# Up product of a routed expert layer with the weights as the stationary operand, in a one-core graph and mixture-of-experts kernel

**Profile.** How to read it: one execution, slowest core, us unless ns; L and a number is a source line. 1 busy time by engine, 2 the same in 40 slices (tenths; PEclk the granted TensorE clock), 3 DMA queues, 4 the chain that set the end, 5 groups by cost and what they waited for, 6 DMA issues and landing times. The chain is left out here.

```text
span 1207.8 us, 20685 instructions
## 1 busy us (share of the span) xinstructions
PE 624.3 (52%) x3797; PEld 426.0 (35%) x3798; DVE 700.2 (58%) x1976; ACT 498.7 (41%) x1008; POOL 653.7 (54%) x698
## 2 busy tenths in 40 slices
PE   3453122122122131221211579449999999999995
PEld 2331111111111111110101349116666666666673
DVE  4366776876876876555555353945455554554552
ACT  1234443543543544333333245524444444444442
POOL 1027777777777777777775540024444444444442
PEclk9685555555555555555555695559999999999997
DMA  4136777777778777656655366512112222222210
GB/s 157 55 126 216 233 249 275 242 243 277 243 246 279 244 248 241 199 185 202 196 190 183 92 196 284 182 53 34 32 30 41 35 38 40 35 40 40 33 19 1
DMA packets 75694, 179.66 MB, mean 149 GB/s; under 512 B 13568, under 2 KB 42262, under 8 KB 73362
## 3 DMA queue, kind: packets, MB, share of 16 engines
q1 hardware_dynamic: 41762, 105.98, 24.0%
q0 software_dynamic: 32016, 71.11, 22.9%
q10 hardware_dynamic: 1888, 2.27, 0.6%
HBM read 100.97 MB, written 80.24 MB: 150 GB/s over the span
## 5 line engine op out<-in xcount | busy, mean ns | idle before, releaser
L625 POOL DMA_INDIRECT arena<-h_rows,arena x416 | 449.3, 1080 | 127.6 <-issue 99.5
L660 ACT ACTIVATE arena<-arena 128x256 f32<-128x256 f32 x416 | 201.2, 504 | 322.1 <-DMA arena<-h_rows,arena 305.1
L792 DVE SCALAR_TENSOR_TENSOR arena<-arena 128x256 f32<-128x256 f32 x416 | 199.8, 480 | 188.3 <-ACT arena L660 186.1
L1336 POOL DMA_INDIRECT out_dram<-xs x56 | 89.2, 1593 | 159.0 <-ACT xs L1413 158.1
L1505 PE MATMUL ps<-arena,xs 128*128 x1344 | 157.6, 274 | 2.2 <-DVE xs L1445 2.2
L1482 PE MATMUL ps<-arena,xs 128*128 x672 | 156.3, 383 | 3.2 <-DVE xs L1426 0.9
L1505 PEld LDWEIGHTS ps<-arena,xs 128*128 128x128 f16 x1344 | 132.1, 98 | 30.5 <-issue 3.0
L1445 DVE SCALAR_TENSOR_TENSOR xs<-ps,sh,xs 128x512 f16<-128x512 f32 x112 | 78.9, 747 | 86.5 <-ACT xs L1406 86.5
L894 PE MATMUL ps<-ident,wm 128*1 128x128 f32 x32 | 9.4, 396 | 223.2 <-DVE wm L729 223.2
L1397 ACT ACTIVATE xs<-xs 128x512 f32<-128x512 f32 x112 | 70.5, 630 | 112.1 <-DVE xs L1436 111.2
L803 DVE TENSOR_SCALAR arena<-arena 128x128 bf16<-128x128 bf16 x416 | 110.2, 265 | 0.0
(11 more groups left out here) (245 smaller groups left out, 988.2 us busy)
## 6 DMA issues: line engine op xcount, KB each, us to landing
running_max<-arena SPq DMA_DIRECT2D x104, 512.0 KB, 3.4
arena<-in_L_ffn_W_dram SPq DMA_DIRECT2D x16, 1024.0 KB, 6.5
w_parts<-arena SPq DMA_DIRECT2D x8, 1024.0 KB, 10.3
arena<-h_rows,arena POOLq DMA_INDIRECT x416, 3.3
arena<-w_parts SPq DMA_DIRECT2D x1, 5120.0 KB, 28.9
arena<-in_L_ffn_b_dram SPq DMA_DIRECT2D x1, 4096.0 KB, 13.9
ffn_in<-xs SPq DMA_DIRECT2D x1, 3300.0 KB, 11.8
h_rows<-arena SPq DMA_DIRECT2D x25, 128.0 KB, 1.7
```

What stands on the lines that cost most here:

```text
L625: pool.indirect_dma_start(gath[:, s, :], None, h_dram, bass.IndirectOffsetOnAxis(idxg[:, k, s:s + 1], 0), bounds_check=last_h, oob_is_err= ...
L660: act.activation(run[:, k, s, :], gath[:, s, :], ACT.Copy, scale=col(w_e, g * G + s)).then_inc(s_scaled, 1)
L792: dve.scalar_tensor_tensor(out=run[:, k, s, :], in0=before, scalar=col(flag, g * G + s), in1=run[:, k, s, :], op0=ALU.add, op1=ALU.max).th ...
L1336: pool.indirect_dma_start(out, bass.IndirectOffsetOnAxis(back[:, u % 2, 0:1], 0), yw[:, u % 2, :], None, bounds_check=last_tok, oob_is_err ...
```

**Timings so far.**

| before | |
|---|---|
| median of three timed runs | 1210.84 us (1208.68 to 1211.60) |
| span of the profiled execution, first to last instruction | 1207.8 us (its own time isn't listed apart from the three runs) |
| granted TensorE clock, 800 to 900 us / 900 to 1180 us | mostly full / 1.00 |
| busy in 1000 to 1100 us: TensorE, VectorE, ScalarE, GpSimd | 94.0, 53.6, 46.7, 44.8 us |
| VectorE, one call: bias of a half (L1436), low half (L1445), output bias (L1451) | 746, 747, 484 ns |
| ScalarE, one call: gelu (L1397), high half (L1406), weighing (L1413) | 630, 676, 508 ns |
| up products of two tiles that are two rounds apart start at | 1006.44 and 1020.26 us |
| the load of the up bias onto all partitions | 4096 KB, 13.9 us from issue to landing |

**Task.**

```python
def _L0_ffn_ref(x, Wg, bg, W1, b1, W2, b2):
    gate_logits = xf @ Wg + bg
    top_w, top_i = jax.lax.top_k(gate_logits, TOP_K)      # TOP_K = 2
    top_w = jax.nn.softmax(top_w, axis=-1)
    w_dense = jnp.sum(jax.nn.one_hot(top_i, E) * top_w[..., None], axis=1)
    out = jnp.zeros_like(xf)
    for e in range(E):
        h = jax.nn.gelu(xf @ W1[e] + b1[e], approximate=False)
        out = out + w_dense[:, e:e + 1] * (h @ W2[e] + b2[e])
x = x + _L0_ffn_ref(_layernorm(x)[None], ...)[0]
```

**Modification.** The up product takes 128x128 blocks of W1 as the stationary operand and the transposed tokens (128 columns) as the moving one, so the hidden tile comes out with hidden units on the partitions, and its eight transposes are gone. The bias is one value per partition and block: it is read from b1T, made once near the start by one more transpose and a copy, and the load that spread b1 over all partitions is dropped. The product and the split hidden tile have two buffers each in place of one. On VectorE and ScalarE all work on a hidden tile stands in one function, `hidden(n + 1)`, ahead of the output of tile n.

```diff
@@ -202,6 +202,7 @@
         b1_row = sb("b1_row", [NEXP * KH, 1])
+        b1T = sb("b1T", [P, NEXP * KH])
@@ -706,7 +707,8 @@
-                dve.wait_ge(s_bm, 1)
+                dve.wait_ge(s_bm, 2)
+                link(dve.tensor_copy(b1T[:, :], ps[:, 3, 64:64 + NEXP * KH]))
                 link(dve.tensor_reduce(b1max[:, :], ps[:, 3, 0:NEXP * KH].rearrange("p (e c) -> p e c", c=KH), AX.X,
@@ -862,6 +864,8 @@
             def _(pe):
                 pe.wait_ge(s_bd, 1)
                 pe.matmul(ps[:, 3, 0:NEXP * KH], ones[0:NEXP * KH, :], b1_diag[:, :], start=True, stop=True)\
+                  .then_inc(s_bm, 1)
+                pe.transpose(ps[:, 3, 64:64 + NEXP * KH], b1_n[:, :], ident[0:NEXP * KH, 0:NEXP * KH])\
                   .then_inc(s_bm, 1)
@@ -932,7 +936,6 @@
...
-        b1_s = arena[:, B1_AT:B2_AT].rearrange("p (e h) -> p e h", e=NEXP)
@@ -951,7 +954,6 @@
...
-                load(b1_s.rearrange("p e h -> p (e h)"), b1.rearrange("e h -> (e h)").partition_broadcast(P), s_w)
@@ -959,7 +961,7 @@
...
-                sp.wait_ge(s_w, 64)
+                sp.wait_ge(s_w, 48)
@@ -1272,7 +1274,7 @@
...
-        s_gp, s_hh, s_hl = sem("hidden_transposed"), sem("hiddenT_high"), sem("hiddenT_ready")
+        s_hh, s_hl = sem("hidden_high"), sem("hidden_split")
@@ -1301,11 +1303,11 @@
             .rearrange("p (q a c t) -> p q a c t", q=2, a=2, c=KD)
         pre = over_x(HID)
         hid = over_x(HID)
-        hidT = over_x(KH * P, dt=F16).rearrange("p (a c t) -> p a c t", a=2, c=KH)
+        hidT = over_x(2 * KH * P, dt=F16).rearrange("p (q a c t) -> p q a c t", q=2, a=2, c=KH)
         yb = over_x(2, D)
         yw = over_x(2, D)
         assert at_xs[0] <= (NT + 1) * XW
-        XP, HP, GP, YP = (0, 7), 1, 3, 5
+        XP, HP, YP = (0, 7), (1, 3), 5
         HALF = KH // 2
 
         with nc.Block() as block:
@@ -1349,7 +1351,7 @@
 
 
 
-            def pipeline(eng, tokens, turn_round, hidden, output):
+            def pipeline(eng, tokens, hidden, output):
 
 
                 ahead = eng.alloc_register("experts_ahead")
@@ -1360,7 +1362,6 @@
                     e = [(pack >> (3 * j)) & (NEXP - 1) for j in range(RING + 1)]
                     for u in range(RING):
                         n = it * RING + u
-                        turn_round(n, e[u])
                         if not last or u + 2 < RING:
                             tokens(it, n + 2, u + 2)
                         if not last or u + 1 < RING:
@@ -1389,22 +1390,18 @@
                     act.activation(tgT[:, u % 2, 0].rearrange("p c t -> p (c t)"), ps[:, XP[u % 2], 0:D], ACT.Copy,
                                    scale=XSCALE).then_inc(s_xh, 1)
 
-                def gelu(n, q, e):
+                def hidden(n, q, e):
                     for half in range(2):
-                        act.wait_ge(s_pre, 2 * n + half + 1)
+                        act.wait_ge(s_pre, 2 * (n + 1) + half + 1)
+                        act.wait_ge(s_hl, 2 * n + half + 1)
+                        at = slice(half * 512, (half + 1) * 512)
+                        act.activation(hid[:, at], pre[:, at], ACT.Gelu).then_inc(s_gel, 1)
                         if half == 0:
-                            act.wait_ge(s_gp, 2 * n)
-                        act.activation(hid[:, half * 512:(half + 1) * 512], pre[:, half * 512:(half + 1) * 512],
-                                       ACT.Gelu).then_inc(s_gel, 1)
-
-                def high_h(n, e):
-                    for half in range(2):
-                        act.wait_ge(s_gp, 2 * n + half + 1)
-                        if half == 0:
-                            act.wait_ge(s_yp, n)
+                            act.wait_ge(s_yp, n - 1 + CREDIT)
+                        act.wait_ge(s_gel, 2 * n + half + 1)
                         settle(act)
-                        act.activation(hidT[:, 0, half * HALF:half * HALF + HALF, :].rearrange("p c t -> p (c t)"),
-                                       ps[:, GP + half, :], ACT.Copy, scale=col(sh, e)).then_inc(s_hh, 1)
+                        act.activation(hidT[:, q, 0, half * HALF:half * HALF + HALF, :].rearrange("p c t -> p (c t)"),
+                                       hid[:, at], ACT.Copy, scale=col(sh, e)).then_inc(s_hh, 1)
 
                 def weigh(it, n, u, e):
                     act.wait_ge(s_yb, n + 1)
@@ -1414,12 +1411,14 @@
                                    scale=col(tg[:, u], D + e)).then_inc(s_yw, 1)
                 high_x(0, 0, 0)
                 high_x(0, 1, 1)
-                gelu(0, 0, None)
-                pipeline(act, high_x, high_h, gelu, weigh)
+                hidden(0, 0, first_expert(act))
+                pipeline(act, high_x, hidden, weigh)
 
             @block.vector
             def _(dve):
                 dve.sem_inc(s_xe, CREDIT)
+                dve.sem_inc(s_pre, 2)
+                dve.sem_inc(s_hl, 2)
 
                 def low_x(it, n, u):
                     dve.wait_ge(s_xh, n + 1)
@@ -1428,38 +1427,40 @@
                                              in1=tgT[:, u % 2, 0].rearrange("p c t -> p (c t)"),
                                              op0=ALU.mult, op1=ALU.subtract).then_inc(s_xe, 1)
 
-                def bias_h(n, q, e):
+                def hidden(n, q, e):
                     for half in range(2):
                         dve.wait_ge(s_hp, 2 * (n + CREDIT) + half + 1)
                         dve.wait_ge(s_gel, 2 * n)
-                        b = b1_s[:, bass.ds(e, 1), half * 512:(half + 1) * 512].rearrange("p a h -> p (a h)")
-                        dve.scalar_tensor_tensor(out=pre[:, half * 512:(half + 1) * 512], in0=ps[:, HP + half, :],
+                        b = b1T[:, bass.ds(e * KH + half * HALF, HALF)].unsqueeze(2).to_broadcast([P, HALF, P])
+                        at = slice(half * 512, (half + 1) * 512)
+                        dve.scalar_tensor_tensor(out=pre[:, at].rearrange("p (c t) -> p c t", t=P),
+                                                 in0=ps[:, HP[q] + half, :].rearrange("p (c t) -> p c t", t=P),
                                                  scalar=col(k1, e), in1=b, op0=ALU.mult, op1=ALU.add)\
                            .then_inc(s_pre, 1)
-
-                def low_h(n, e):
                     for half in range(2):
                         dve.wait_ge(s_hh, 2 * n + half + 1)
-                        part = [hidT[:, a, half * HALF:half * HALF + HALF, :].rearrange("p c t -> p (c t)")
+                        part = [hidT[:, q, a, half * HALF:half * HALF + HALF, :].rearrange("p c t -> p (c t)")
                                 for a in range(2)]
-                        dve.scalar_tensor_tensor(out=part[1], in0=ps[:, GP + half, :], scalar=col(sh, e),
-                                                 in1=part[0], op0=ALU.mult, op1=ALU.subtract).then_inc(s_hl, 1)
+                        dve.scalar_tensor_tensor(out=part[1], in0=hid[:, half * 512:(half + 1) * 512],
+                                                 scalar=col(sh, e), in1=part[0], op0=ALU.mult, op1=ALU.subtract)\
+                           .then_inc(s_hl, 1)
 
                 def bias_y(it, n, u, e):
-                    dve.wait_ge(s_yp, n + 1)
+                    dve.wait_ge(s_yp, n + 1 + CREDIT)
                     dve.wait_ge(s_yw, n - 1 + CREDIT)
                     dve.scalar_tensor_tensor(out=yb[:, u % 2, :], in0=ps[:, YP + u % 2, 0:D], scalar=col(k2, e),
                                              in1=b2_s[:, bass.ds(e, 1), :].rearrange("p a d -> p (a d)"),
                                              op0=ALU.mult, op1=ALU.add).then_inc(s_yb, 1)
                 low_x(0, 0, 0)
                 low_x(0, 1, 1)
-                bias_h(0, 0, first_expert(dve))
-                pipeline(dve, low_x, low_h, bias_h, bias_y)
+                hidden(0, 0, first_expert(dve))
+                pipeline(dve, low_x, hidden, bias_y)
 
             @block.tensor
             def _(pe):
                 pe.sem_inc(s_xp, RING)
                 pe.sem_inc(s_hp, 2 * CREDIT)
+                pe.sem_inc(s_yp, CREDIT)
 
                 def turn_x(it, n, u):
                     pe.wait_ge(s_xg[u % RING], (it + u // RING) * 16 + 16)
@@ -1476,22 +1477,14 @@
                     pe.wait_ge(s_xe, n + 1 + CREDIT)
                     pe.wait_ge(s_pre, 2 * n)
                     for half in range(2):
-                        for c in range(KD):
-                            for a, b in PASSES:
-                                w = w1_p[:, bass.ds(e, 1), b, c * HID + half * 512:c * HID + (half + 1) * 512]
-                                last = pe.matmul(ps[:, HP + half, :], tgT[:, q, a, c, :],
-                                                 w.rearrange("p a h -> p (a h)"), start=(c + a + b == 0),
-                                                 stop=(c == KD - 1 and (a, b) == PASSES[-1]))
+                        for j in range(half * HALF, half * HALF + HALF):
+                            for c in range(KD):
```

(20 more changed lines are left out.)

**Predicted.** The gather loop, not TensorE, was taken to bound the expert stage: 1210.8 us, plus 11 (0.2 us for about 50 tiles), minus 4 at the ends, about 1218 us; range 1198 to 1244 us.

**Outcome.** Run time went up by 4.5%.

The changed kernel took 1264.8 us (median of 4, 1260.2 to 1279.8) against 1210.42 us before; the ratio is 1.0446, 95% interval 1.0416 to 1.0476. It is slower by 4.5%. The run of 1279.8 us fell in a slower state and is left out of the ratio; the median of the other three is 1261.0 us. The profiled execution took 1260.2 us; its span is 1258.5 us, 50.7 us more than before.

What follows compares the result with a forecast made beforehand.

Steps and rivals of the forecast that it cites:

- TensorE's own work: Expert stage: transposes go (minus about 0.8 us a tile), 48 weight loads hide, 0.1 us added; about 5.7 us a round.
- The gather loop: Expert stage: gather four tiles ahead issued only after this tile's scatter; two rounds, 13.8 us, become 14.1 to 14.3 us.
- The later weighing: VectorE and ScalarE finish the next tile's hidden halves first; this tile's output is weighed 0.3 to 0.5 us later.
- The ends: First and last tile of the expert stage: a transposing step less at each, about 4 us back.
- The load of the bias: Bias load and its removal: said to end nothing that the prediction could see; no time counted for it.
- A lower clock: TensorE: more idle time may drop its granted clock, which lengthens the upper side of the range; no size given.

**Why the prediction was wrong.**

**What decided the outcome.** The up product went from 2.6 to 4.3 us a tile, because TensorE's queue works out 32 block addresses a tile from the expert's number where it had 8, and each delays the load behind it: 124 ns apiece. With every up product reading the blocks of one fixed expert it took 2.68 us at full clock. The up product lies in the loop that ran the stage before (turn, up, down, output bias, weighing, scatter, gather of the tile four ahead, turn), once in two rounds. So two rounds near 1010 us grew from 13.82 to 15.64 us: 1.72 us of that is the up product, 0.1 us the rest. Over the 54 rounds from the second up product to the last the stage grew by 52.0 us, 1.9 us in two rounds. The first up product started 2.8 us later than before, and the two ends of the stage were 4.1 us shorter: together the 50.7 us by which the span grew. The eight transposes that went were outside this loop, and what they gave back showed only at the ends.

**The total: 1218 us, 1244 at most.** The direction was right and the size too small by 47 us; about what the longer up product costs (28 x 1.72 = 48 us).

**TensorE's own work: 5.7 us a round, with 0.1 us for the 48 weight loads of the up product.** Wrong, and the step that failed. The prediction took the loads as hidden, from sixteen products of 32 columns with a load each, which follow one another every 27 ns. Those loads have fixed addresses; the ones of the up product don't. With the addresses fixed, and nothing else changed, the up product took 2.68 us at full clock, so the loads do hide: the columns and the loads were costed right, the operations that make their addresses were not in the sum. They cost 1.6 us a tile (4.31 against 2.68 us) where the sum had 0.1. TensorE's round is 7.2 us, more than before (6.3), not less. (The prediction's own terms, 6.3 - 0.8 + 0.1, make 5.6, and its 0.2 us for about 50 tiles makes 10 us, not 11; neither matters beside this.)

**The gather loop bounds two rounds, and the transposes are not in it.** Right as a mechanism; its forecast of 14.1 to 14.3 us for two rounds became 15.64 through the up product that it contains. From weighing to turn it stayed at 6.9 us. Issuing the gather ahead of the scatter, but still behind the end of the scatter before, brought some 20 us back in the changed kernel (1241 us). Freeing it from both in the kernel before brought 32 us (1178.7 us), and TensorE's waits for gathers were gone.

**The later weighing: 0.3 to 0.5 us.** The order of the work is as forecast, the size was off here. The output bias starts 0.47 us after the down product's end, against 0.35 before, and the weighing 1.3 us after it instead of 1.1: with an up product of 4.3 us the vector work has time to finish. With the addresses of W1 fixed, the output bias did come 0.4 to 0.7 us later than before, counted from the start of the down product: 3.37 us after it where the up product ahead ran at the low clock (1007.53 to 1010.90), 3.67 us where that product took 2.68 us (1022.18 to 1025.85), against 2.96 us in the kernel before.

**The ends: minus 4 us.** Right: from the first up product to the second 5.0 us instead of 6.9, and from the last one's start to the end of the span 22.5 instead of 24.7 us.

**The load of the bias gives nothing.** Right: from the first gate transpose (725.37 us) to the first turn of the expert stage (805.39) there are 80.0 us, and there were 80.2. The 2.6 us by which the first turn comes later were there ahead of the routing (the last sixteen products of 32 columns start at 664.00 us instead of 661.05). The run with fixed addresses, the same kernel up to there, reached its first turn at 802.1 us, so this looks like variation between executions.

**A lower clock.** It was named as a risk and didn't come: 1.00 from 900 us to the last rounds, as before. It came where the up product was made short by fixed addresses: TensorE then waited 2.9 to 3.5 us in every second round, and in 15 of 22 cases the up product behind the wait took 4.0 to 5.1 us instead of 2.68.

**Is the cause proven?** That the addresses make the up product long is shown by the run with fixed ones. That this long up product made the 50 us is read from the trace of the changed kernel, where the loop contains it. Taking the addresses away does not give the 50 us back: that run still took 1259 us, ratio 1.0411. In it the other parts of the change came to bear. The shorter up product lengthened the waits, and the low clock behind them cost 1.2 us in two rounds on average. The output bias came 0.4 to 0.7 us later. And the gather of every second round took 1.57 us to issue instead of 1.08, since it began while VectorE worked out a low half from SBUF: all 25 gathers that did so from 830 us on were stretched and ended 0.95 us after that operation, and the other 25 were not. In the kernel before, the low half read PSUM, and no gather was stretched. So the change had more than one way to lose against this loop.

With the fixed addresses and the gather freed from the scatters, the transposed product took 1189 us, and the kernel with the transposes and the same free gather 1179 us: the serial order of VectorE and ScalarE (6.6 us a round) then costs more than eight transposes save. Three things were not tried: another order of that work, an up product that reads the right expert with fewer address operations, and the changed kernel with its real addresses and the free gather, which would price the addresses alone.

**What to carry to other kernels.**

Count the instructions on an engine's queue beside the matmuls: a block chosen through a register costs one register operation for each distinct address, and cutting the moving side from 512 to 128 columns multiplied those by four while it left a quarter of the time to hide each one. Before counting a saving on the busiest engine, follow the chain that holds two rounds together (here through a gather issued only after a scatter); a wait of 0.76 us in every second round was the sign that TensorE was not the limit. And when a dependent issue is moved forward, check what it now stands behind: one wait too early turned a gain of 32 us into a loss of 22. Last, note which memory a VectorE operation reads once a buffer has moved: a low half read from SBUF instead of PSUM added 0.5 us to each GpSimd gather that began during it.

**What the runs showed of the hardware.**

- A register operation of 46 ns on TensorE's queue kept the weight load that uses it 95 ns behind its own start, 124 ns for each in a stream: 48 products of 128 columns with 32 such operations took 4.2 us. With 256 moving columns behind each load (the down product, 16 such operations and 24 products in 2.64 us) it doesn't show.
- Load and product pairs of 128x128 and 128 columns ran at 56 ns a pair at full clock (2.68 us for 48), the loads wholly hidden.
- With fixed addresses, idle time of 2.9 to 3.5 us before a turn was followed in 15 of 22 cases by an up product at the lower clock (4.0 to 5.1 us instead of 2.68 for 48 products; after one such wait the granted clock was 0.72 and 0.55 over the next 4.6 us), and in 7 it was not. With waits of about 1 us a round the clock stayed at 1.00.
- An indirect gather issued by GpSimd while VectorE ran an operation with both tiles in SBUF (the low half, 0.75 us) ended 0.95 us after that operation in all 25 cases from 830 us on, and took 1.47 to 1.60 us instead of 1.07. During VectorE operations that read PSUM it took 1.07 or 1.08 us (6 cases there, 34 in the kernel before). With the gather ahead of the scatter the scatters were stretched in the same way, from 1.59 to as much as 2.10 us.
